# Sandwich layer on eight cores: row maxima's products in the form 128x128, and a rearranged end

**Profile.** The page is one execution under the profiler, slowest core; times in us unless marked ns, Lnnn a source line. Parts: engine busy times, 40 slices in busy tenths (PEclk is TensorE's granted clock), DMA queues, the critical chain, the costliest instruction groups (busy, mean ns, idle before and its releaser), DMA issues.

```text
span 173.8 us, 5340 instructions; the slowest of 8 cores (169.0 to 173.8 us)
## 1 busy us (share of the span) xinstructions
PE 148.4 (85%) x1994; PEld 106.2 (61%) x1994; DVE 136.0 (78%) x321; ACT 127.8 (74%) x263; POOL 111.2 (64%) x162
## 2 busy tenths in 40 slices
PE   7578287789999989997999999999999995798740
PEld 2222153545876878685778868877888884653530
DVE  1876248989899988888698979789897789456683
ACT  4136076978899997998799899989989994443702
POOL 1540664969786986798379969957778937033331
PEclk9978969999999999999999999999999999999975
DMA  4999996763730860192049008604900000000002
GB/s 139 205 280 172 201 178 135 175 145 66 191 85 0 190 138 12 37 234 67 4 96 219 22 6 203 133 6 113 207 18 4 2 4 0 6 0 0 4 0 60
DMA packets 13178, 16.31 MB, mean 94 GB/s; under 512 B 1632, under 2 KB 9184, under 8 KB 13152
## 3 DMA queue, kind: packets, MB, share of 16 engines
q1 hardware_dynamic: 12720, 15.77, 40.6%
q10 hardware_dynamic: 432, 0.20, 0.4%
HBM read 5.60 MB, written 0.26 MB: 34 GB/s over the span
## 4 chain that ended last, share of the span: by engine, by line
PE 42%; POOL 15%; DVE 14%; DMA 10%; issue 8%; ACT 5%; SPq 3%; POOLq 0%; ACTq 0%; DVEq 0%
POOL p_lo L1161 13%; DMA w_raw<-wv 8%; PE st_ps L643 5%; PE st_ps L645 4%; DVE part_max L968 4%; PE o_ps L680 4%; PE s_ps L620 3%; PE o_ps L684 3%; PE o_ps L681 3%; PE misc_ps L533 3%; PE misc_ps L535 3%; PE misc_ps L534 3%; DMA ks_all<-k_lo 2%; PE s_ps L622 2%; PE misc_ps L568 1%
## 5 line engine op out<-in xcount | busy, mean ns | idle before, releaser
L1161 POOL TENSOR_TENSOR p_lo<-p_f,p_hi 128x448 f16<-128x448 f32 (+1 forms) x69 | 73.9, 1082 | 22.8 <-ACT p_hi L831 18.5
L968 DVE TENSOR_REDUCE part_max<-s_ps 128x1 f32<-128x512 f32 (+1 forms) x80 | 53.9, 683 | 10.4 <-PE s_ps L622 9.0
L822 ACT ACTIVATE p_f<-st_ps 128x448 f32<-128x448 f32 (+1 forms) x80 | 44.8, 562 | 7.4 <-PE st_ps L646 6.9
L831 ACT CAST p_hi<-p_f 128x448 f16<-128x448 f32 (+1 forms) x76 | 44.2, 581 | 0.0
L680 PE MATMUL o_ps<-v_ext,p_hi 128*128 128x65 f16 x300 | 33.0, 193 | 0.0
L643 PE MATMUL st_ps<-qs_all,ks_all 128*128 128x512 f16 (+7 forms) x128 | 32.8, 285 | 0.1
L681 PE MATMUL o_ps<-v_ext,p_hi 128*128 128x64 f16 x300 | 32.9, 193 | 0.0
L684 PE MATMUL o_ps<-v_ext,p_lo 128*128 128x65 f16 x300 | 29.8, 194 | 0.0
L680 PEld LDWEIGHTS o_ps<-v_ext,p_hi 128*128 128x128 f16 x300 | 27.2, 98 | 3.3
L645 PE MATMUL st_ps<-qs_all,ks_all 65*128 65x448 f16 (+6 forms) x112 | 29.1, 273 | 0.0
L681 PEld LDWEIGHTS o_ps<-v_ext,p_hi 128*128 128x128 f16 x300 | 26.1, 97 | 1.8
(11 more groups left out here) (223 smaller groups left out, 347.7 us busy)
## 6 DMA issues: line engine op xcount, KB each, us to landing
ks_all<-k_hi SPq DMA_DIRECT2D x14, 256.0 KB, 3.6
qs_all<-q_hi SPq DMA_DIRECT2D x14, 192.0 KB, 3.7
ks_all<-k_lo SPq DMA_DIRECT2D x14, 128.0 KB, 3.1
qs_all<-aux_q SPq DMA_DIRECT2D x3, 384.0 KB, 10.3
qs_all<-q_hi SPq DMA_DIRECT2D x14, 64.0 KB, 3.6
qs_all<-q_lo SPq DMA_DIRECT2D x14, 64.0 KB, 2.2
ks_all<-aux_k SPq DMA_DIRECT2D x3, 256.0 KB, 13.7
x_sb<-xk SPq DMA_DIRECT2D x2, 256.0 KB, 4.1
```

The costliest lines, as they stand in the source:

```text
L822: nc.scalar.activation(p_f[:, j, 0:SLOT_WIDTH[j]], st_ps[:, (h * NS + j) % 2, 0:SLOT_WIDTH[j]], ACT.Exp).then_inc(exp_done, 1)
L831: nc.scalar.copy(slot_part(p_hi, h, j), p_f[:, j, 0:SLOT_WIDTH[j]]).then_inc(hi_done["act"], 1)
L968: nc.vector.tensor_reduce(part_max[:, h % 2, cols], s_ps[:, n % 2, 0:len(parts) * keys].rearrange("p (i k) -> p i k", k=keys), AX_X, ALU.m ...
L1161: gp.tensor_tensor(slot_part(p_lo, h, j), p_f[:, j, 0:SLOT_WIDTH[j]], slot_part(p_hi, h, j), ALU.subtract).then_inc(lo_done["pool"], 1)
```

**Timings so far.**

| what | time |
|---|---|
| median of 3 runs | 176.13 us (175.46 to 176.64) |
| the profiled execution | 175.62 us, span of its slowest core 173.8 us |
| PE busy, of the span | 148.4 us (85%) |
| DVE, ACT, POOL busy | 136.0, 127.8, 111.2 us |
| the last head's value products end | 149.5 us |
| output projection ends | 153.2 us |
| first feed-forward product starts | 161.5 us |
| last down product ends | 168.5 us |
| last sum ends, then the store | 171.6 us, 173.8 us |
| ACT's last high part `p_hi` ends | 145.3 us |

**Computes.**

```python
x = x + layernorm(attn(layernorm(x), wq, wk, wv, wo))
x = x + layernorm(ffn(layernorm(x), w_gate, w_up, w_down))
# attn: softmax(mask(q k^T / 8)) v per head, heads concatenated, @ wo.T
# ffn: h = silu(x @ (w_gate/127).T) * (x @ (w_up/127).T);  h @ (w_down/127).T
```

**Patch.** The product that turns the row maxima into a row took one column of `neg_max` as its weights and wrote one row; now it takes that column repeated 128 times, and writes 128 equal rows, of which one is read as before. The last head's value products go slot of keys by slot of keys rather than block by block; ScalarE makes all high parts, VectorE all low parts of the last head; the transposes of the pair before come ahead of the slots on TensorE and the first half of the last head is divided after slot 3. Layer norms behind the projections subtract the mean before the reciprocal deviation is there, and one VectorE operation scales and adds the residual (`centred`, `scaled_sum`); ScalarE no longer takes part in them. The six gate products stand in one row on VectorE, ScalarE makes all high parts of `h`, and the down products go by hidden block. Three fewer products of zeros are made.

```diff
-DVE_HI = {(HEADS - 2, 4)} | {(HEADS - 1, j) for j in (0, 1, 3)}
-DVE_LO = {...} | {(HEADS - 1, j) for j in (0, 2, 4)}
+DVE_LO = {...} | {(HEADS - 1, j) for j in range(NS)}
-KEEP_WARM = (26, 4, 1)
+KEEP_WARM = (23, 4, 1)
-END = (...
-    + [("st", LAST, 4), ("end", LAST, 0), ("pv", LAST - 1, 2), ("pv", LAST - 1, 3)]
-    + [("pv", LAST, i) for i in range(BLOCKS)]
-    + misc_items(("o", PAIRS - 2, 0), ("o", PAIRS - 1, 0), ("o", PAIRS - 1, 1)) + [("y", PAIRS - 2, 0)]
-    + [("y", PAIRS - 1, 0), ("y", PAIRS - 1, 1)]
+LAST_SCORES = (...
+    + [("st", LAST, 4), ("pv", LAST - 1, 2), ("pv", LAST - 1, 3), ("end", LAST, 0)]
+LAST_SLOTS = [("slot", LAST, j) for j in range(NS)]
+LAST_OUT = (misc_items(("o", PAIRS - 1, 0), ("o", PAIRS - 1, 1))
+            + [("y", PAIRS - 2, 0), ("y", PAIRS - 1, 0), ("y", PAIRS - 1, 1)])
+END = LAST_SCORES + misc_items(("o", PAIRS - 2, 0)) + LAST_SLOTS + LAST_OUT
+END_DVE = LAST_SCORES + LAST_SLOTS + misc_items(("o", PAIRS - 2, 0)) + LAST_OUT
...
-                        last = mm(bank[HEAD:HEAD + 1, i * P:(i + 1) * P], neg_max[:, u % 2, c:c + 1], ident16[:, :],
+                        last = mm(bank[:, i * P:(i + 1) * P], neg_max[:, u % 2, c:c + 1].to_broadcast([P, P]),
+                                  ident16[:, :], start=True, stop=True)
...
+            def last_slot(h, j):
...
+                todo = [(t, i) for t in SLOTS[j] for i in range(t // 2, BLOCKS)]
+                todo.sort(key=lambda ti: ti[1] // 2)
+                wait_hi(pe, h, j)
+                for t, i in todo:
+                    part(p_hi, t, i, high_cols, WIDE, start=(j == 0 and i % 2 == 0))
+                    part(p_hi, t, i, low_cols, HEAD)
+                wait_lo(pe, h, j)
+                for n, (t, i) in enumerate(todo):
+                    last = part(p_lo, t, i, high_cols, WIDE, stop=(j >= NS - 2))
+                    if j == NS - 2 and i < 2 and todo[n + 1][1] >= 2 or j == NS - 1 and n == len(todo) - 1:
+                        last.then_inc(pv_done, 2)
...
             def down(m):
-                pe.wait_ge(h_lo_by_pool, min((m + 1) * HB, POOL_H))
-                if m == 1:
-                    pe.wait_ge(h_lo_by_dve, 2 * HB - POOL_H)
-                for c in range(2):
...
+                for hb in range(HB):
+                    n, wf = m * HB + hb, fT[:, 2, hb * P:(hb + 1) * P]
+                    pe.wait_ge(h_hi_done, n + 1)
+                    for c in range(2):
+                        mm(z_tok(m)[c], h_hi[:, m, hb, c * P:(c + 1) * P], wf, start=(hb == 0), stop=False)
...
+                    for c in range(2):
+                        last = mm(z_tok(m)[c], h_lo[:, m, hb, c * P:(c + 1) * P], wf, start=False, stop=(hb == HB - 1))
...
             silu(0, 0)
             silu(0, 1)
+            silu(0, 2)
             h_high(0, 0)
-            silu(0, 2)
+            silu(1, 0)
+            silu(1, 1)
             h_high(0, 1)
-            silu(1, 0)
+            silu(1, 2)
             h_high(0, 2)
-            silu(1, 1)
-            silu(1, 2)
-            h_high(1, 1)
-            for m in range(2):
-                norm(6 + m, zn[:, 2 * m, :], z_tok(m)[0])
+            for hb in range(HB):
+                h_high(1, hb)
...
+            def centred(ln, d, s, done):
+                dve.wait_ge(aggr_done[ln], 1)
+                for c, (to, of) in enumerate(zip(d, s)):
+                    last = ts(to, of, mv[:, ln, c, 0:1], None, ALU.subtract)
+                last.then_inc(done, 1)
+
+            def scaled_sum(ln, d, a, b, centred_done, done):
+                dve.wait_ge(centred_done, ln % 2 + 1)
                 dve.wait_ge(rstd_done[ln], 1)
...
+                for c in range(2):
+                    last = stt(out=d[:, ln % 2 * 2 + c, :], in0=a[:, ln % 2 * 2 + c, :], scalar=rstd[:, ln, c:c + 1],
+                               in1=b[:, ln % 2 * 2 + c, :], op0=ALU.mult, op1=ALU.add)
+                last.then_inc(done, 1)
...
-            for m in range(2):
-                stats(2 + m, y_tok(m))
-                variance(2 + m, 2, ATT_EPS)
-            shift_of(2)
-            shift_of(3)
+            stats(2, y_tok(0))
+            variance(2, 2, ATT_EPS)
+            stats(3, y_tok(1))
+            centred(2, [yn[:, c, :] for c in range(2)], y_tok(0), y_centred)
+            variance(3, 2, ATT_EPS)
             dve.wait_ge(xo_in, 16)
-            add(x1, xo_sb, yn, 2, x1_done)
+            scaled_sum(2, x1, yn, xo_sb, y_centred, x1_done)
+            centred(3, [yn[:, 2 + c, :] for c in range(2)], y_tok(1), y_centred)
             x1_stats(0)
+            scaled_sum(3, x1, yn, xo_sb, y_centred, x1_done)
             variance(4, 2, EPS)
-            add(x1, xo_sb, yn, 3, x1_done)
             x1_stats(1)
+            centred(4, [x1c[:, 0, :]], [x1[:, 0, :]], x1_centred)
+            variance(5, 2, EPS)
             x1_norm(0)
-            variance(5, 2, EPS)
+            centred(5, [x1c[:, 1, :]], [x1[:, 2, :]], x1_centred)
             x1_norm(1)
...
-            gated(1, 0)
-            h_high(0)
-            gated(1, 1)
-            gated(1, 2)
-            h_high(2)
-            h_low(1)
-            h_low(2)
+            for m in range(2):
+                for hb in range(HB):
+                    gated(m, hb)
+            for n in range(POOL_H, 2 * HB):
+                h_low(n)
             for m in range(2):
                 dve.wait_ge(z_ready, m + 1)
                 stats(6 + m, z_tok(m))
                 variance(6 + m, 2, EPS * FFN_DIV * FFN_DIV)
+                centred(6 + m, [zn[:, 2 * m + c, :] for c in range(2)], z_tok(m), z_centred)
             for m in range(2):
-                z_norm(m)
-                add(out_sb, x1, zn, 6 + m, out_ready)
+                scaled_sum(6 + m, out_sb, zn, x1, z_centred, out_ready)
```

More of the change, by code:

```diff
@@ L87 @@
 MAX_ORDER = [3, 2, 0, 1]
-DVE_HI = {(HEADS - 2, 4)} | {(HEADS - 1, j) for j in (0, 1, 3)}
-DVE_LO = {(h, 2) for h in range(0, 11, 2)} | {(HEADS - 2, j) for j in (2, 3)} | {(HEADS - 1, j) for j in (0, 2, 4)}
-def hi_by(h, j):
-    return "dve" if (h, j) in DVE_HI else "act"
+DVE_LO = {(h, 2) for h in range(0, 11, 2)} | {(HEADS - 2, j) for j in (2, 3)} | {(HEADS - 1, j) for j in range(NS)}
 def lo_by(h, j):
@@ L156 @@
 LAST = HEADS - 1
-END = (
+LAST_SCORES = (
     [("st", LAST, 0), ("st", LAST, 1), ("pv", LAST - 1, 0), ("st", LAST, 2), ("st", LAST, 3), ("pv", LAST - 1, 1)]
-    + [("st", LAST, 4), ("end", LAST, 0), ("pv", LAST - 1, 2), ("pv", LAST - 1, 3)]
-    + [("pv", LAST, i) for i in range(BLOCKS)]
-    + misc_items(("o", PAIRS - 2, 0), ("o", PAIRS - 1, 0), ("o", PAIRS - 1, 1)) + [("y", PAIRS - 2, 0)]
-    + [("y", PAIRS - 1, 0), ("y", PAIRS - 1, 1)]
-)
+    + [("st", LAST, 4), ("pv", LAST - 1, 2), ("pv", LAST - 1, 3), ("end", LAST, 0)]
+)
+LAST_SLOTS = [("slot", LAST, j) for j in range(NS)]
[3 more added lines that the diff above has]
+END_DVE = LAST_SCORES + LAST_SLOTS + misc_items(("o", PAIRS - 2, 0)) + LAST_OUT
 def beside():
@@ L203 @@
 MISC = [i[1:] for i in ITEMS if i[0] == "misc"]
-ITEMS_DVE = START_DVE + ITEMS[len(START):]
+ITEMS_DVE = START_DVE + ITEMS[len(START):-len(END)] + END_DVE
 LOW_ORDER = [i[1:] for i in ITEMS_DVE if i[0] == "misc" and i[1] != "m" and i[1:] not in STAGED]
@@ L280, in build @@
         rstd = sb("rstd", [P, 8, 4], F32)
-        shift = sb("shift", [P, 8, 2], F32)
         minus_half = sb("minus_half", [P, 4], F32)
@@ L286, in build @@
         x1n = sb("x1n", [P, BLOCKS, DIM], F32)
+        x1c = sb("x1c", [P, 2, DIM], F32)
         x1T_hi = sb("x1T_hi", [P, 2, TOK], F16)
@@ L346, in build @@
                              "f_cast", "xv_made"))
-        stats_done, aggr_done, veps_done, rstd_done, shift_done, act_normed, dve_normed = (
-            [sem(f"{n}{i}") for i in range(8)]
-            for n in ("stats_done", "aggr_done", "veps_done", "rstd_done", "shift_done", "act_normed", "dve_normed"))
+        stats_done, aggr_done, veps_done, rstd_done = (
+            [sem(f"{n}{i}") for i in range(8)] for n in ("stats_done", "aggr_done", "veps_done", "rstd_done"))
+        act_normed, dve_normed = ([sem(f"{n}{i}") for i in range(2)] for n in ("act_normed", "dve_normed"))
+        y_centred, x1_centred, z_centred = (sem(n) for n in ("y_centred", "x1_centred", "z_centred"))
         xn_done = sem("xn_done")
@@ L355, in build @@
         st_ready, exp_done = sem("st_ready"), sem("exp_done")
-        hi_done = {e: sem(f"hi_by_{e}") for e in ("act", "dve")}
+        hi_done = sem("hi_done")
         lo_done = {e: sem(f"lo_by_{e}") for e in ("dve", "pool")}
@@ L361, in build @@
             sem(n) for n in ("x1_done", "x1_turned", "x1T_hi_done", "x1T_lo_done"))
-        gate_up_ready, silu_done, h_done, h_hi_by_act, h_hi_by_dve, h_lo_by_pool, h_lo_by_dve, z_ready, out_ready = (
-            sem(n) for n in ("gate_up_ready", "silu_done", "h_done", "h_hi_by_act", "h_hi_by_dve", "h_lo_by_pool", "h_lo_by_dve",
+        gate_up_ready, silu_done, h_done, h_hi_done, h_lo_by_pool, h_lo_by_dve, z_ready, out_ready = (
```

(117 more changed lines are left out.)

**Estimate beforehand.** The prediction took TensorE to bound 45 to 137 us and a chain of single waits the rest. Its terms 1.5, 1.4, 0.6, 0, 1.7 and 0.4 sum to 5.6 us, taken as 5.0: 171.1 us, range 169.0 to 173.8.

**After the run.** New time over old: 0.968, so faster.

The changed kernel took 170.36 us in the median of four runs (169.25 to 171.34), the kernel before 175.89 in the four runs beside them: ratio 0.968, 95% interval 0.9596 to 0.9763. The profiled execution took 171.18 us; the span of its slowest core is 169.4 us.

The account below looks back on a forecast made before the run.

Parts of the forecast that it names:

- Row maxima: Heads of the stretch bound by TensorE: full-width weights save 0.10 to 0.18 us per head, 1.5 us after part is lost.
- Last head: Final products: VectorE's quicker low parts and only 12 products behind the last save 1.4 us; half the transposes remaining, another 0.6.
- Attention norm: Norm after attention: VectorE takes over ScalarE's normalisation, the shift operations go; these cancel, 0 us.
- Gate: Gate and down products: casts go to ScalarE, two down products follow the last low part; end near 166.7, saving 1.7 us.
- last norm: Final layer norm at the kernel's end: without the hop to ScalarE it saves 0.4 us.
- general discount: Whole kernel: the summed gain of 5.6 us taken as 5.0 because estimates of hidden stages run high.
- The half clock that the forecast feared: Tail: sparser products run at half clock, one of three grounds for about 176.5 us; no chance of its own given.

**Why the prediction came out near, and where its steps missed.**

Forecast were 171.1 us, range 169.0 to 173.8; measured were 170.36. The main cause of the gain is what was taken out from behind the last head's last score: from the last row-maxima product to the last projection product the cores took 14.79 us in the mean before and 12.60 after, 2.2 of the 5.2 us by which the spans fell. On the six cores that kept the full clock there before it is 1.9 us (14.5 to 12.6); on the two others TensorE's granted clock had been 0.50 for a part of the stretch. The second is the row maxima's products, 1.45 us.

- **Row maxima, forecast 1.5 us.** It held. Heads 2 to 15 fell from 94.89 to 93.44 us; with one-column weights put back alone they took 94.79. The reason is the two changes of width: TensorE started the first one-column product 0.307 us after the 512-column matmul ahead of it, and the next full-width matmul 0.152 us after the last one; with 128 columns these distances are 0.215 and 0.056. The narrow products themselves pass as fast as the wide ones, 0.055 us apart. With the column repeated 64 times instead, the stretch took 94.99 us and both waits were back. Weights of 65 rows and all 128 columns stand in the same stretch and cost no such wait (at most 0.007 us in the median), so it hangs on the columns; whether on their number or on their place (both narrow forms write from partition 64 on) is not shown. The Trainium skill, "TensorE: Matmul & The Clock Gate", section "Weight-path perf modes", states that the fast weight load is on when the number of weights is 128 and the type isn't float32; the loads of 64 columns (about 108 ns), slower than those of 128 (97 ns), agree. That leaving this quick form causes the waits is not shown: by that rule float32 weights don't have it either, and yet the float32 transposes follow and precede float16 matmuls here without a wait (at most 0.003 us). The column repeated by a step of zero loads in 97 ns, as 128 real columns do.
- **Last head, forecast 1.4 us from the products and 0.6 from the transposes.** The sum held, a premise did not. The forecast gave the change to the quicker low parts as well as to the order, and had GpSimd's low part of 1.35 us on the path. But the last low part ended later than before, 9.78 us after the last row-maxima product rather than 9.36; with two of the low parts given back to GpSimd the stretch took 12.41 us, and with VectorE's casts put back too 12.54, both no worse than 12.60. The order alone is worth 1.16 us (block by block it took 13.76): the last value product came 9.94 us after the last row-maxima product rather than 11.11, because only four low products are left behind the last low part, and not 42. (The forecast had 12; of its 60 products in a row before, the trace has 54 behind GpSimd's last low part.) Another 0.70 us are the transposes and copy of the pair before, now made ahead: from the last value product to the first projection product it was 2.08 us before and 1.38 with blocks but early transposes. That share is read from the timelines, as no run moved the transposes alone.
- **Attention norm, forecast 0.** It gave 0.68 us. The forecast counted operations that VectorE gains and loses, and missed one wait: before, the second half's variance stood behind the first half's normalisation, which waits for GpSimd's power (the reciprocal deviation), 0.7 to 0.8 us. With that order put back the stretch took 8.70 us, against 7.88 after and 8.56 before. So the order is the gain, and the rest of the new form there cost 0.14.
- **Gate 1.7 and last norm 0.4, forecast together 2.1.** They gave 0.55 us in the mean, and 0.4 against the four cores that kept the full clock before; this is the step that failed, twice over. First, the forecast had the last down product 1.7 us sooner (1.8 by its own two times), limited by ScalarE's casts. It came 5.82 us after the first gate product instead of 6.50 at full clock, 0.7 sooner: on the slowest core, where the first gate product stands at 157.73 us, the casts had ended at 162.29, but TensorE still waited for GpSimd's fourth low part, which ended at 162.98, and for VectorE's second, at 163.26. Second, not even that reached the end. Before, VectorE had made the first half's statistics at 167.14 to 168.12 us, beneath the second half's down products. Now the first half's down products end at about 162.5 us while VectorE is still at its two low parts (1.24 us, to 163.26), and the first half's statistics and centring, 1.4 us to 164.66, stand uncovered behind them. With the two low parts and their four products left out, gate to end took 11.11 us instead of 11.71. The term of the last norm was nothing: with the last norm put back to the form shared with ScalarE it took 11.67. Part of the price is the low parts' own time: 1.24 us for the two while GpSimd worked at `h`, against 0.75 us before, when GpSimd was done. The Trainium skill, "SBUF — State Buffer", section "Who interferes with whom", states that a VectorE instruction with two inputs in SBUF contends with a GpSimd instruction that reads SBUF; the two traces agree, but no run here took GpSimd's work away alone.

That the total came near is in part luck. The terms that were too small and too large nearly cancelled: 5.6 us by the sum, 4.9 by the four stretches (1.45 + 2.19 + 0.68 + 0.55), of which about 0.5 is the half clock that some cores had before, and that no term of the forecast counted. The step from 5.6 down to 5.0 was a general discount, worked out from no row. The other 0.3 us of the spans lie ahead of head 2, where only the row maxima's products of the first two heads were changed and the start varies by 4 us and more from core to core. The half clock that the forecast feared for the last products did not come: on the slowest core the granted clock was 1.00 from 45 to 163.6 us, when the last down product ends, and no other core's fell ahead of that product. Before, the last down products of the slowest core started 0.11 us apart; after, 0.055.

**What to carry to other kernels.**

A few products with narrow weights between full-width ones can be dearer than wide ones, because TensorE waited at both changes of width (about 0.19 us for a group of four here); repeat the column to the full width where the extra rows have somewhere to go. Behind the last wait of a phase count what still has to pass, and move ahead whatever is ready sooner: that, and not the speed of the engine that makes the last operand, was the gain in the last head. When a path is shortened on one engine, list what another engine did beneath it before, since that work comes out into the open. Compare stretches on cores with the same granted clock: here a part of the gain in two stretches was the clock of the kernel before.

**What the runs showed of the hardware that was not expected.**

A load of 64 columns took about 108 ns, one of 128 columns 97 and one of a single column 82, and yet four products with weights of one width follow each other at 0.055 us whichever it is (0.08 us at most, between the first two of 64 columns). The cost came where one- or 64-column weights followed 128-column ones, and where they gave way to them: about 0.09 and 0.10 us each time. VectorE's low part of 448 columns took 0.61 to 0.62 us alone in the changed kernel, and 1.10 us for the last slot when two low parts were GpSimd's again, while GpSimd's took 1.04 us there.
